# A second message buffer with the product ahead of the selection matrix, and edge lists copied into slot order and fetched four slots at a time

## The edit

`msg` gets two buffers by the parity of the pass. On VectorE the product (`messages`) now stands ahead of the selection matrix (`select`); the wait for the matmuls of the pass before moves with `select`, and TensorE waits for `select`. At a tile's start the division of the tile before stands between the two. While the first projection runs, SyncE copies the edge lists, in chunks of 8 slots, from device memory to device memory in the order in which the ring takes them. In the layers it then loads the lists of four slots with two DMAs into one half of 8 list buffers, once the slot five before the batch is done. GpSimd waits for a list once in four slots and, for each slot, for `select` of the slot four before. Some control values move by a column, and a few small tiles move into memory that is free at the time. The core of the diff:

```diff
 RING = 4
+LISTS = 2 * RING
 LEAST = 5
-CTL = 9
+BATCH = 4
+CHUNK = 8
...
+        row_lists = nc.dram_tensor("row_lists", ((TOTAL_MAX + 2 * CHUNK) * SLOT * 2,), I32).ap()
+        dst_lists = nc.dram_tensor("dst_lists", ((TOTAL_MAX + 2 * CHUNK) * SLOT,), U16).ap()
...
-        meta = sb("meta", [P, RING, CH, 2], I32)
-        dstb = sb("dstb", [P, RING, SLOT], U16)
+        meta = sb("meta", [P, LISTS, CH, 2], I32)
+        dstb = sb("dstb", [P, LISTS, SLOT], U16)
...
-        msg = sb("msg", [P, CH, MSG])
+        msg = sb("msg", [P, 2, CH, MSG])
...
+            def keep(at, edge):
+
+                at = nc.s_assert_within(at, 0, TOTAL_MAX, skip_runtime_bounds_check_because="the slots of all tiles are no more")
+                edge = nc.s_assert_within(edge, 0, EP - CHUNK * SLOT,
+                                          skip_runtime_bounds_check_because="the padding holds a chunk beyond the slots of a tile")
+                sp.dma_start(row_lists[bass.ds(at * (2 * SLOT), CHUNK * SLOT * 2)].rearrange("(q f) -> q f", q=16),
+                             a["edges"][bass.ds(2 * edge, CHUNK * SLOT * 2)].rearrange("(q f) -> q f", q=16)).then_inc(chunk_in, 16)
+                sp.dma_start(dst_lists[bass.ds(at * SLOT, CHUNK * SLOT)].rearrange("(q f) -> q f", q=16),
+                             dst16_d[bass.ds(edge, CHUNK * SLOT)].rearrange("(q f) -> q f", q=16)).then_inc(chunk_in, 16)
+
+            def keep_lists(T):
+
+                chunk, start, unshared, last, _, first = tile_loads(sp, T)
+                with sp.Fori(chunk, chunk + (last - unshared) // CHUNK + 1) as c:
+                    g = unshared + (c - chunk) * CHUNK
+                    sp.wait_ge(chunk_in, 32 * c + 32)
+                    sp.sem_inc(slot_taken, 1)
+                    keep(g, start + (g - first) * SLOT)
+
+            sp.wait_ge(ctl_in, 16)
+            sp.wait_ge(d16_out, 16)
+            keep(0, 0)
             first_store(0, 0)
+            keep_lists(0)
             with sp.Fori(0, NT // 2) as i:
                 first_store(2 * i + 1, 1)
+                keep_lists(2 * i + 1)
                 first_store(2 * i + 2, 0)
-            sp.wait_ge(ctl_in, 16)
...
-                with sp.Fori(0, NT) as T:
-                    start, unshared, last, shift, first = tile_loads(sp, T)
-                    with sp.Fori(unshared, last + 1) as g:
-                        edge = edges_of(g, start, first)
-                        r = g % RING
-
-                        sp.wait_ge(msg_ready[l], g + shift)
-                        sp.sem_inc(slot_taken, 1)
-                        sp.dma_start(meta[:, bass.ds(r, 1), :, :].rearrange("p a c w -> p (a c w)"),
-                                     a["edges"][bass.ds(2 * edge, SLOT * 2)].rearrange("(p f) -> p f", p=P)).then_inc(meta_in[l], 16)
-                        sp.dma_start(dstb[:, bass.ds(r, 1), :].rearrange("p a e -> p (a e)"),
-                                     dst16_d[bass.ds(edge, SLOT)].rearrange("(a e) -> a e", a=1).to_broadcast([P, SLOT])
-                                     ).then_inc(dst_in[l], 16)
-                        landed = sp.snap(16 * g)
-                        sp.wait_ge(meta_in[l], landed)
-                        sp.wait_ge(dst_in[l], landed)
-                        sp.sem_inc(meta_ready[l], 1)
-
-                sp.sem_inc(meta_ready[l], 1)
+                def load_batch(b):
+
+                    half = (b % 2) * BATCH
+                    sp.dma_start(meta[:, bass.ds(half, BATCH), :, :].rearrange("p s c w -> p s (c w)"),
+                                 row_lists[bass.ds(b * (BATCH * SLOT * 2), BATCH * SLOT * 2)].rearrange("(s p f) -> p s f", s=BATCH, p=P)
+                                 ).then_inc(meta_in[l], 16)
+                    sp.dma_start(dstb[:, bass.ds(half, BATCH), :].rearrange("p s e -> p (s e)"),
+                                 dst_lists[bass.ds(b * (BATCH * SLOT), BATCH * SLOT)].rearrange("(a e) -> a e", a=1).to_broadcast([P, BATCH * SLOT])
+                                 ).then_inc(dst_in[l], 16)
+
+                sp.wait_ge(slot_done[l], BATCH - 1)
+                load_batch(0)
+                sp.wait_ge(meta_in[l], 16)
+                sp.wait_ge(dst_in[l], 16)
+                sp.sem_inc(list_ready[l], BATCH - 1)
+                with sp.Fori(1, LISTS // BATCH * rounds + 1) as b:
+                    sp.wait_ge(slot_done[l], BATCH * b + (BATCH - 1))
+                    sp.sem_inc(batch_taken, 1)
+                    load_batch(b)
+                    landed = sp.snap(16 * b + 16)
+                    sp.wait_ge(meta_in[l], landed)
+                    sp.wait_ge(dst_in[l], landed)
+                    sp.sem_inc(list_ready[l], BATCH)
...
-                pool.wait_ge(meta_ready[l], 1)
+                            gather_row(0, 0, c, seg_rows[l])
+                pool.wait_ge(list_ready[l], 1)
+                pool.wait_ge(slot_done[l], AHEAD)
                 for c in range(CH):
-                    gather_row(1, c, slot_in[l][1])
+                    gather_row(1, 1, c, slot_in[l][1])
                 with pool.Fori(0, rounds) as i:
-                    for j in range(RING):
-                        before, r = (j + 1) % RING, (j + 2) % RING
-                        pool.wait_ge(meta_ready[l], RING * i + j + 2)
+                    for j in range(LISTS):
+                        m, before, r = (j + 2) % LISTS, (j + 1) % RING, (j + 2) % RING
+                        if m % BATCH == 0:
+                            pool.wait_ge(list_ready[l], LISTS * i + j + 2)
+                            pool.sem_inc(round_taken, 1)
+                        pool.wait_ge(slot_done[l], LISTS * i + (j + 2 + AHEAD - RING))
                         pool.sem_inc(round_taken, 1)
                         for c in range(CH):
-                            gather_row(r, c, slot_in[l][r])
+                            gather_row(m, r, c, slot_in[l][r])
                             if c + 2 == CH:
-                                announce(before, i + 1)
-                announce(1, rounds + 1)
+                                announce(before, 2 * i + j // RING + 1)
+                announce(1, 2 * rounds + 1)
...
                     selectT(g_next, T_next, selT_ready[l])
-                    if opening:
-                        dve_v.tensor_scalar(iota_t[:], iota, base[:, bass.ds(T, 1)], None, ALU.add)
-                        dve.drain()
+
+                def messages(g, n):
+
+                    dve.wait_ge(ex_ready[l], n)
+                    dve_v.tensor_tensor(
+                        msg[:, bass.ds(n % 2, 1), :, :].rearrange("p a c (h d) -> p (a c) h d", h=H),
+                        rows_of(g)[:, :, 0:MSG].rearrange("p c (h d) -> p c h d", h=H),
+                        ex_p.unsqueeze(3).to_broadcast([P, CH, H, D + 1]), ALU.mult)
+
+                def select(g, n, done):
+
                     dve.wait_ge(agg_done[l], n)
                     dve_v.tensor_tensor(sel[:], iota_t[:].unsqueeze(1).to_broadcast([P, CH, P]),
-                                        meta[:, bass.ds(g % RING, 1), :, 1:2].rearrange("p a c w -> p (a c) w").to_broadcast([P, CH, P]),
-                                        ALU.is_equal)
-
-                def messages(g, n):
-
-                    dve.wait_ge(ex_ready[l], n)
-                    dve_v.tensor_tensor(
-                        msg[:].rearrange("p c (h d) -> p c h d", h=H),
-                        rows_of(g)[:, :, 0:MSG].rearrange("p c (h d) -> p c h d", h=H),
-                        ex_p.unsqueeze(3).to_broadcast([P, CH, H, D + 1]), ALU.mult).then_inc(msg_ready[l], 1)
+                                        meta[:, bass.ds(g % LISTS, 1), :, 1:2].rearrange("p a c w -> p (a c) w").to_broadcast([P, CH, P]),
+                                        ALU.is_equal).then_inc(done, 1)
...
-                    last, shift, first, end1, end2, g_next = tile_slots(dve, T)
+                    unshared, last, shift, first, end1, end2, g_next = tile_passes(dve, T)
                     n_first = dve.snap(first + shift)
                     logits(T, first, n_first, first + 1, T, True)
+                    messages(first, n_first)
                     if previous is not None:
                         divide(previous)
-                    messages(first, n_first)
+                    select(first, n_first, tile_first[l])
                     if previous is not None:
                         activate(previous)
+                        dve.sem_inc(tile_opened, 1)
+                        with dve.Fori(unshared, first + 2):
+                            dve.sem_inc(slot_done[l], 1)
+                    else:
+                        dve.drain()
+                        dve.sem_inc(slot_done[l], 1)
                     after(0)
                     for part, (begin, end) in enumerate(((first + 1, end1), (end1, end2), (end2, last))):
                         with dve.Fori(begin, end) as g:
                             n = dve.snap(g + shift)
```

(124 more changed lines are left out.)

38 lines of the change are left out of this document (17 added, 21 removed).

## What the kernel has to compute

```python
h = (x @ W).reshape(N_NODES, HEADS, HEAD_DIM)
el = jnp.einsum('nhd,hd->nh', h, al)
er = jnp.einsum('nhd,hd->nh', h, ar)
e = jax.nn.leaky_relu(el[src] + er[dst], negative_slope=NEG_SLOPE_ATTN)
m = jax.ops.segment_max(e, dst, num_segments=N_NODES)
ex = jnp.exp(e - m[dst])
s = jax.ops.segment_sum(ex, dst, num_segments=N_NODES)
a = ex / s[dst]
msg = h[src] * a[:, :, None]
out = jax.ops.segment_sum(msg, dst, num_segments=N_NODES)
```

## Where the time went without the edit

| | |
|---|---|
| time, median of 3 | 9347.2 us (9344.99 to 9357.44) |
| profiled execution | 9315.72 us, span 9313.9 us |
| PE (matmul) busy | 6230.4 us, 67% |
| VectorE busy | 4824.8 us, 52% |
| GpSimd busy (the indirect DMA instructions) | 4562.7 us, 49% |
| ScalarE busy | 1960.6 us, 21% |
| passes over a slot, all layers | 1320 (440 a layer) |
| slots gathered, all layers | 1179 (393 a layer), 4 indirect DMAs each |
| mean DMA rate over the span | 98 GB/s |

### One profiled run, no edit

The page is one execution under the profiler, slowest core; times in us unless marked ns, Lnnn a source line. Parts: engine busy times, 40 slices in busy tenths (PEclk is TensorE's granted clock), DMA queues, the critical chain, the costliest instruction groups (busy, mean ns, idle before and its releaser), DMA issues.

```text
span 9313.9 us, 136817 instructions
## 1 busy us (share of the span) xinstructions
PE 6230.4 (67%) x28326; PEld 4793.9 (51%) x28327; DVE 4824.8 (52%) x10758; ACT 1960.6 (21%) x5913; POOL 4562.7 (49%) x4723
## 2 busy tenths in 40 slices
PE   3555665666665555656666665557777788888889
PEld 2344444444443444444444443445656666777778
DVE  4445555555555445555655565444544444444444
ACT  2000000111111000000000000012333444445555
POOL 0665555555554655655554554655444433333332
PEclk9666667777887666677777776668889999999999
DMA  4444444444443444444444444443333332222221
GB/s 159 114 111 110 113 104 103 112 107 106 109 109 94 114 110 111 114 108 108 110 105 100 104 101 96 113 109 95 91 83 80 78 74 73 69 68 72 64 63 43
DMA packets 638573, 909.78 MB, mean 98 GB/s; under 512 B 271426, under 2 KB 484555, under 8 KB 638411
## 3 DMA queue, kind: packets, MB, share of 16 engines
q0 software_dynamic: 226368, 676.39, 28.5%
q1 hardware_dynamic: 369546, 192.99, 9.2%
q10 hardware_dynamic: 42624, 40.02, 1.3%
HBM read 868.05 MB, written 40.87 MB: 98 GB/s over the span
## 4 chain that ended last, share of the span: by engine, by line
PE 31%; issue 18%; DVEq 14%; DVE 14%; DMA 7%; another core or an unknown queue 6%; SPq 6%; ACT 3%; POOL 1%; ACTq 0%; POOLq 0%
PE bank L1256 18%; DMA dstb<-dst_d 7%; PE bank L1182 6%; DVE msg L974 5%; PE bank L1193 4%; DVEq L957 4%; DVEq L238 3%; SPq L329 3%; DVE sel L967 2%; DVEq L993 2%; DVE selT L945 1%; DVE lg L956 1%; DVE lg L959 1%; ACT L468 1%
## 5 line engine op out<-in xcount | busy, mean ns | idle before, releaser
L355 POOL DMA_INDIRECT gat<-table,meta x4716 | 4561.6, 967 | 4662.4 <-SPq L337 3042.3
L1256 PE MATMUL bank<-msg,sel 128*128 128x264 f32 x10560 | 3907.6, 532 | 2240.6 <-DVE msg L974 1610.2
L1256 PEld LDWEIGHTS bank<-msg,sel 128*128 128x128 f32 x10560 | 2603.4, 258 | 2942.6 <-DVE msg L974 1722.3
L974 DVE TENSOR_TENSOR msg<-gat,bank 128x1056 f32<-128x1056 f32 x1320 | 1647.2, 1248 | 662.9 <-ACT bank L475 550.3
L967 DVE TENSOR_TENSOR sel<-iota_t,meta 128x512 f32<-128x512 f32 x1320 | 912.4, 691 | 1692.2 <-PE bank L1256 813.3
L473 ACT ACTIVATE ex<-lg 128x32 f32<-128x32 f32 x1320 | 299.2, 227 | 5567.1 <-DVE lg L961 3944.9
L956 DVE TENSOR_REDUCE lg<-bank 128x64 f32<-128x192 f32 x1320 | 466.3, 353 | 754.2 <-issue 419.8
L1182 PEld LDWEIGHTS bank<-xT,w 128*128 128x128 f32 x6272 | 782.7, 199 | 33.6 <-issue 14.9
L1182 PE MATMUL bank<-xT,w 128*128 128x128 f32 x6272 | 795.9, 283 | 3.9 <-issue 3.9
L1228 PEld LDWEIGHTS bank<-uvb,selT 128*128 128x128 bf16 x5292 | 354.0, 108 | 852.1 <-issue 474.6
L1193 PE MATMUL bank<-w,region 128*128 128x256 f32 x3136 | 754.7, 384 | 11.5 <-issue 6.4
(11 more groups left out here) (185 smaller groups left out, 2592.9 us busy)
## 6 DMA issues: line engine op xcount, KB each, us to landing
dstb<-dst_d SPq DMA_DIRECT2D x1179, 128.0 KB
gat<-table,meta POOLq DMA_INDIRECT x4716
meta<-in_edges SPq DMA_DIRECT2D x1179, 4.0 KB
table<-hrow ACTq DMA_DIRECT2D x98, 140.0 KB
w<-in_W SPq DMA_DIRECT2D x2, 4096.0 KB
table<-hrow SPq DMA_DIRECT2D x49, 140.0 KB, 1.8
region<-xnT_d ACTq DMA_DIRECT2D x50, 128.0 KB
region<-qT_d ACTq DMA_DIRECT2D x50, 128.0 KB
```

Of the source, the lines that this page charges most:

```text
L355: pool.indirect_dma_start(gat[:, r, c, :], None, table[l], bass.IndirectOffsetOnAxis(meta[:, r, c, 0:1].bitcast(U32), 0)).then_inc(s_done, 16)
L974: dve_v.tensor_tensor(msg[:].rearrange("p c (h d) -> p c h d", h=H), rows_of(g)[:, :, 0:MSG].rearrange("p c (h d) -> p c h d", h=H), ex_p. ...
L1256: last = pe.matmul(acc[:, 0:MSG], sel[:, c, :], msg[:, c, :], start=False, stop=False)
```

## Forecast, written ahead of the run

A dependence ring of `sel`, `msg` and matmuls bounds the first two layers, with no engine full; gather and VectorE limits are close. 9347 - 1060 (layers one and two) - 50 (layer three) + 40 (start) gives about 8,280 us, between 7,880 and 8,720.

## On the chip

New time over old: 1.0901, so slower.

| | before | after |
|---|---|---|
| time, median | 9351.1 us (10 runs) | 10197.8 us (10 runs) |
| ratio | | 1.0901, 95% interval 1.0881 to 1.0922 |
| profiled span | 9313.9 us | 10183.4 us |
| first selection of layer one reaches TensorE at | 205 us | 511 us |
| layer one, first to last pass | 2740 us | 2884 us |

The layer times run from the matmuls of a layer's first pass to those of its last. The start lost 306 us, the layers 144, 177 and 240 us; together 867 of the 869.5 us by which the span grew.

The account below looks back on a forecast made before the run.

Parts of the forecast that it names:

- The ring of selection, matmuls and next selection: Layers one and two: with the product off the dependence ring, a turn takes 4.8 us, 1.1 us less, at the lower clock.
- the 1,060 us of the forecast: Layers one and two: saving expected in both together, 530 us per layer.
- 6.7 and 5.5: Layers one and two: us per pass with tile work, 6.7 before (some 5,900 us for 880 passes), 5.5 expected after.
- GpSimd waits mostly because the ring is full: GpSimd's gather: lists by four take its list waits away, though it waited mostly on the full ring; no size given.
- The three limits (ring, gather, VectorE): Layers one and two: limits near 4.5 to 5 us with tile work between them, so 5.5 us per pass expected.
- a floor of 5.1 us a slot: GpSimd's gather: four indirect DMAs of 0.97 us, about 0.3 us between them; 4.5 us per pass, 2,000 us per layer.
- The third layer, 50 us less: Layer three: up to 0.69 us more on some 235 passes against about 1.2 us less on 200 others; 50 us less.
- the selection behind the product: Layer three, VectorE: `sel`, before hidden in the wait for the exponential, costs up to 0.69 us on some 235 passes.
- The start, 40 us: Start of the kernel: the copies of lists cost some 40 us.
- The way to the other side: GpSimd held by larger list batches: layers one and two gain nothing, layer three and start pay; about 9,550 us; slower: 0.06.

Follow-up runs that it names:

- the order alone: Against the kernel before: product ahead of selection and two message buffers, but lists one slot at a time from the edges, no copies at the start; 9563.8 us, ratio 1.0244.

## Afterwards

### Why the prediction was wrong

The forecast was 8,280 us (7,880 to 8,720); measured were 10,198 us against 9,351 before. The main cause is that the new lists let GpSimd issue its indirect DMAs in long unbroken runs, and while such a run lasts (a row of indirect DMAs that start at most 1.7 us apart) many of TensorE's signals that its matmuls are done come late, which means over 1.5 us after the matmul's record begins: 5.8 us in the mean of the late ones instead of 3.5. A pause of GpSimd after every second slot, with all else as in the change, took 681 us off (9,517 us). The second cause is the copying of the lists, which made the first layer start 306 us later.

- **The ring of selection, matmuls and next selection gets a turn of 4.8 us: right in the turn, too large in what it saves.** An undisturbed turn took 4.96 us instead of 5.96. With only one of four indirect DMAs made per slot, the changed kernel's first two layers took 4,201 us and the old one's 4,678, 477 us apart. That is under half of the 1,060 us of the forecast: with the gather out of the way a pass took 5.3 us before and 4.8 us after with its share of tile work (4,678 and 4,201 us over 880 passes), where the forecast had 6.7 and 5.5; it had booked on the ring what was in part the gather's. The base was too large as well: the matmuls of the first pass stand at 218 us and those of layer three's first at 5,739 us, not near 400 and 6,300, so layers one and two took 5,443 us and 6.2 us a pass, not 5,900 and 6.7. From 6.2 to the 5.5 that was forecast is some 600 us, by an estimate from these numbers, not 1,060.
- **GpSimd waits mostly because the ring is full, so taking its list waits away costs nothing: the step that failed.** The three limits (ring, gather, VectorE) were taken as independent, and the gather as a floor of 5.1 us a slot. But a signal that is issued while a run lasts can be held until it is over, the likelier the later in the run: late were 73 of 601 issued during the first four indirect DMAs of a run, 285 of 478 during the fifth to eighth and 175 of 176 during later ones. The old wait for a list of each slot, 3,042 us in all, broke the runs: 60 of 9 and more DMAs in the first two layers, 169 after the change. So what looked like idle time of an engine off the path was what let TensorE report.
- **Lists by four, or the order?** Mostly the lists: alone they cost 712 us, some 305 of them at the start; the order alone costs 221 us, with 464 late signals seen in the first two layers instead of 394; GpSimd's waits for lists rose by 337 us with it as well, and how its cost divides was not shown, but in the kernels with a quarter of the indirect DMAs the whole change shortens every layer. The four in a batch is not the point: fetched one at a time, eight ahead, the lists cost more still (10,463 us).
- **The third layer, 50 us less: wrong, 240 us more.** The forecast feared the selection behind the product. That isn't what showed: with a quarter of the indirect DMAs this layer is 110 us shorter after the change, and with the pause after two slots it takes 3,583 us instead of 3,748. The lateness seen in this layer adds up to 732 us after the change, 347 before and 197 with that pause. The part left there (3,508 before) was not taken apart.
- **The start, 40 us: mis-sized, 306 us.** The copies go out in pairs 3.3 us apart, and the stores of the first projection stand behind them in SyncE's order; ScalarE waited 342 us for those stores. With the lists of before the start was back at 205 us.
- **The way to the other side,** the forecast's strongest rival, was named as larger batches holding GpSimd back, at 9,550 us. It was the reverse: GpSimd was held back too little.

Why the indirect DMAs hold the signals stays open. Shown is that it is not the bytes (a tenth of each row: 10,315 us, signals as late) and not the number (a pause after each slot: 1 of 1,675 late), but how many follow without a pause. Nor do transfers pile up: the gather's packets end 1.5 us after the last DMA of a run, short or long. Whether the matmuls themselves end late or only their signals isn't shown either, since the ends of matmuls in the trace are modelled.

### What to carry to other kernels

Before a wait is taken from an engine off the critical path, ask what it does while it no longer waits, and whom that disturbs; here a pause put back into the gather won 681 us. If a wait ends with a releaser that no record shows ("remote", or an unknown queue in the chain on one core), compare the time of the signal with that of the work that sends it, and look which other engine was busy in between. Copies that save loads later belong where no store of the critical path queues behind them; such a place was not tried here.

### What the runs showed of the hardware

Signals of matmuls can arrive long after the matmuls' records end: two that were issued 2.3 us apart arrived 0.06 us apart, 7.4 and 5.3 us after the records' ends. VectorE's and ScalarE's came on time: of 302 recorded signals of `lg`, `selT` and `ex` during the fifth or a later DMA of a run none was late. SyncE slowed too: the record of its `dstb` load takes 0.70 us in the median during the ninth or a later DMA of a run, 0.34 during the first four. With no run of indirect DMAs over 4, 1 of 1,675 signals was late; with none over 8 the late ones, 17%, were 3.1 us late in the mean.

The Trainium skill, SBUF — State Buffer, section "Who interferes with whom", says: "DMA never contends with a compute engine." That speaks of the memory's ports and not of signals, and the run with a tenth of the bytes (10,315 us, against 10,198) fits it. But while GpSimd issued its DMAs in long runs, what TensorE reports came 5.8 us late in the mean over the late signals; for the time it is this measurement that decides.
